# Mamba step size and its product with the inputs: computed on GpSimd between two of its dBu products instead of on VectorE

### What is the reference?

```python
def _mamba(x, wi, cw, cb, xpw, dw, db, Alog, Dp, wo):
    ...
    u = _silu(u)                                   # the inputs, after the convolution
    ...
    dt = jax.nn.softplus(jnp.einsum('blr,cr->blc', dt_in, dw) + db)   # the step size
    A = -jnp.exp(Alog)

    def step(h, inp):
        dt_t, B_t, C_t, u_t = inp
        dA = jnp.exp(dt_t[..., None] * A)
        h = dA * h + (dt_t * u_t)[..., None] * B_t[:, None, :]
        y = jnp.einsum('bcn,bn->bc', h, C_t)
        return (h, y)
    ...
```

### What does the change do?

The additions that make dt and the product du = dt x u leave VectorE's softplus block, which keeps the polynomial and the patch. GpSimd does them as `step_size(j + 1)`, after dBu of state 11 and ahead of dBu of state 12; `step_size(0)` runs before its first dBu. Ahead of dBu of state 10 GpSimd now waits for the patch of the next item instead of its du, and, as before, for `back(j - 2)`.

```diff
@@ VectorE, soften(j)
                 v.copy_predicated(ln[:, :, 0:n], small[:, :, 0:n], t).then_inc(patched, 1)
-                dve.wait_ge(patched, j + 1)
-                dve.wait_ge(d_read, 2 * j + 2)
-                v.tensor_tensor(dt[:, j % 2, :, 0:n], pos[:, :, 0:n], ln[:, :, 0:n], ALU.add).then_inc(dt_done, 1)
-                dve.wait_ge(dt_done, j + 1)
-                dve.wait_ge(u_gated, j + 1)
-                if j >= 2:
-                    dve.wait_ge(dBu_ready, DST * (j - 1))
-                v.tensor_tensor(du[:, j % 2, :, 0:n], dt[:, j % 2, :, 0:n], u[:, j % 2, :, 0:n], ALU.mult).then_inc(du_done, 1)
@@ GpSimd
+            def step_size(j):
+                l, at, n = item(j)
+                pool.wait_ge(patched, j + 1)
+                pool.wait_ge(d_read, 2 * j + 2)
+                g_.tensor_tensor(dt[:, j % 2, :, 0:n], pos[:, :, 0:n], ln[:, :, 0:n], ALU.add).then_inc(dt_done, 1)
+                pool.wait_ge(dt_done, j + 1)
+                pool.wait_ge(u_gated, j + 1)
+                if j >= 2:
+                    pool.wait_ge(dBu_ready, DST * (j - 1))
+                g_.tensor_tensor(du[:, j % 2, :, 0:n], dt[:, j % 2, :, 0:n], u[:, j % 2, :, 0:n], ALU.mult).then_inc(du_done, 1)
+
+            step_size(0)
             for g in range(NI * DST):
...
                 if k == 0:
                     pool.wait_ge(du_done, j + 1)
+                if k == 12 and j + 1 < NI:
+                    step_size(j + 1)
                 if k == 10:
                     if j + 1 < NI:
-                        pool.wait_ge(du_done, j + 2)
+                        pool.wait_ge(patched, j + 2)
                     if j >= 2:
                         pool.wait_ge(m_scaled, j - 1)
```

### Where does the old version spend its time?

One profiled execution on the slowest core, in us unless ns is written; L12 is line 12 of the kernel. 1 busy time (PEld: TensorE's weight loads), 2 busy tenths in 40 slices (PEclk: granted clock), 3 DMA queues, 4 the chain that ended last, 5 costly groups with the idle time before them and its releaser, 6 DMA issues. The chain is left out here.

```text
span 2294.2 us, 48929 instructions
## 1 busy us (share of the span) xinstructions
PE 1841.1 (80%) x19188; PEld 1363.6 (59%) x19188; DVE 1631.2 (71%) x2504; ACT 1325.2 (58%) x2658; POOL 1044.5 (46%) x811
## 2 busy tenths in 40 slices
PE   5888898888988767457747888788578699999998
PEld 3444444444443334344546777666577599999997
DVE  1699999999999993638385442226443489898897
ACT  3777777777777644013434444242355388888886
POOL 0477777777777780440005777400260033333332
PEclk8899999999999998558767999889687699999999
DMA  2434344444444440420025888500650231121000
GB/s 83 135 127 136 123 133 145 128 139 120 135 134 139 136 114 18 102 47 1 16 93 149 251 263 250 158 10 2 213 175 5 86 122 61 65 71 66 23 4 22
DMA packets 91864, 240.84 MB, mean 105 GB/s; under 512 B 16426, under 2 KB 39668, under 8 KB 89204
## 3 DMA queue, kind: packets, MB, share of 16 engines
q1 hardware_dynamic: 76612, 212.07, 29.4%
q0 software_dynamic: 9408, 18.93, 3.8%
q10 hardware_dynamic: 5616, 6.72, 0.9%
HBM read 222.36 MB, written 15.30 MB: 104 GB/s over the span
## 5 line engine op out<-in xcount | busy, mean ns | idle before, releaser
L885 POOL TENSOR_TENSOR dBu<-du,Bs 128x858 f32<-128x858 f32 (+1 forms) x240 | 589.4, 2457 | 231.9 <-DVE hst L809 103.5
L406 PE MATMUL py<-hst,ident 128*128 128x429 f32 (+1 forms) x960 | 418.3, 567 | 96.1 <-DVE hst L819 95.7
L809 DVE TENSOR_TENSOR_SCAN hst<-dA,dBu 128x858 f32<-128x858 f32 (+1 forms) x240 | 457.7, 1907 | 23.9 <-ACT dA L701 23.0
L701 ACT ACTIVATE dA<-dt,negA 128x416 f32<-128x416 f32 (+1 forms) x480 | 269.6, 596 | 183.1 <-DVE hst L809 182.1
L1877 POOL DMA_INDIRECT xi<-token_rows,take x152 | 149.3, 982 | 496.1 <-issue 488.5
L406 PEld LDWEIGHTS py<-hst,ident 128*128 128x128 f32 x960 | 185.8, 205 | 296.6 <-DVE hst L819 167.3
L2402 POOL TENSOR_TENSOR hm<-h,mw 128x264 f32<-128x264 f32 x128 | 90.3, 705 | 410.1 <-DVE h L2383 410.1
L819 DVE TENSOR_TENSOR hst<-hst,Cs 128x858 f32<-128x858 f32 (+1 forms) x240 | 246.8, 1028 | 0.0
L1972 ACT ACTIVATE eh<-ph,wb 128x128 f32<-128x128 f32 x480 | 136.4, 367 | 156.9 <-PE ph L1907 155.2
L2280 PE MATMUL pg<-hs,wh 128*128 128x68 f16 x6144 | 218.0, 194 | 6.4 <-issue 6.4
L2280 PE MATMUL pg<-xm,wi 128*128 128x68 f16 x6144 | 214.0, 195 | 4.9 <-issue 2.0
(11 more groups left out here) (391 smaller groups left out, 3322.1 us busy)
## 6 DMA issues: line engine op xcount, KB each, us to landing
wb<-sf_w SPq DMA_DIRECT2D x96, 514.0 KB, 4.7
Bs<-bc_rows SPq DMA_DIRECT2D x96, 429.0 KB, 4.6
Cs<-bc_rows SPq DMA_DIRECT2D x96, 429.0 KB, 3.5
mw<-route_weights SPq DMA_DIRECT2D x8, 2112.0 KB, 9.9
wb<-gf_w SPq DMA_DIRECT2D x24, 514.0 KB, 5.0
Bs<-bc_rows SPq DMA_DIRECT2D x24, 396.0 KB, 5.0
Cs<-bc_rows SPq DMA_DIRECT2D x24, 396.0 KB, 4.0
mb<-route_masks SPq DMA_DIRECT2D x8, 1088.0 KB, 5.9
```

The costliest lines, as they stand in the source:

```text
L406: return nc.tensor.matmul(out, weight, moving, **kw)
L701: last = a(o, by_seq(dt[:, j % 2, h, 0:n])[:, :, 1:S], ACT.Exp, scale=negA[:, l, h * DST + k:h * DST + k + 1])
L809: v.tensor_tensor_scan(hst[:, g % HR, 0:2 * n], dA[:, g % 2, 0:2 * n], dBu[:, g % 2, 0:2 * n], 0.0, ALU.mult, ALU.add).then_inc(h_ready, 1)
L885: g_.tensor_tensor(dBu[:, g % 2, 0:2 * n].rearrange("p (a n) -> p a n", a=2), du[:, j % 2, :, 0:n], Bs[:, q % NBS, k % BG, 0:n].unsqueeze( ...
```

### How fast was the old version?

| what | value |
|---|---|
| median of three executions | 2297.33 us |
| the profiled execution: time, span | 2296.18 us, 2294.2 us |
| VectorE busy over the span | 1631.2 us (71%) |
| GpSimd busy over the span | 1044.5 us (46%) |
| VectorE scan: count, busy, mean | 240, 457.7 us, 1907 ns |
| VectorE weighing: count, busy, mean | 240, 246.8 us, 1028 ns |
| GpSimd dBu: count, busy, mean, idle before | 240, 589.4 us, 2457 ns, 231.9 us |
| idle of VectorE before its scans | 23.9 us, of which 23.0 us until dA is ready |

### Faster or slower?

The edit hardly moved the run time (+0.5%).

The changed kernel takes 2305.82 us (median of 11 executions, 2301.17 to 2309.79). The kernel before, run beside it, takes 2294.31 us (11 executions, 2287.76 to 2299.43). The ratio is 1.005, with a 95% interval from 1.0036 to 1.0063: slower by 11.5 us.

A forecast was written before the change was run, and what follows sets the result against it. VectorE was taken to set the pace in the Mamba stage, its 29 us gain lost again to waits for dBu. A net loss of 8 us, plus 2 us for the first step size, gave 2306 us, range 2291 to 2319.

The forecast's parts named there:

- VectorE sets the pace of the Mamba stage: Mamba stage: scan and weighing fill VectorE; without dt and du it comes about 2.1 us earlier per item, 29 us in 14.
- the gain comes back as a wait for dBu: GpSimd's queue: dt and du ahead of dBu of state 12 delay its scan, returning the 2.1 us and a little more.
- the scan of state 12 comes 0.6 us later, without LSTM 1.0 us: Scan of state 12: nine items 0.6 us later, three without LSTM 1.0, two first near zero; 8 us in all.
- The first step size costs 2 us: Start of the stage, where everything waits for it: two operations of 1.9 us replace two of 1.05; 2 us.
- The other side: Without the broadcast operand dt and du take 1.6 us each on GpSimd, scan of state 12 comes 1.2 us earlier: 2282 us.
- The terms of the prediction: Whole kernel: 8 us from later scans of state 12 and 2 us from the first step size, forecast 2306 us.

### Why was the prediction right, and where its reasons were not?

The main cause of the slower time: the two operations taken off VectorE were worth 26.8 us, and on GpSimd they cost 38.8 us. With two writes of the same length in their place, 21.7 us of that cost is left: their place in GpSimd's queue ahead of the dBu of state 12, the product that VectorE's scan waits for. The other 17.2 us come from reading SBUF: GpSimd operations that read it and VectorE's weighing (the product of the scanned states with C) stop each other. The profiled executions show the same split where the change works, from the weighing of state 7 to the scan of state 12: 20.2 and 14.7 us, added up over the 13 items in which the kernels differ.

- *VectorE sets the pace of the Mamba stage, and dt and du are worth 2.1 us in each of 14 items, 29 us in all.* Right. With both operations left out from the third item on, the kernel took 2266.98 us beside 2293.74 us, 26.8 us less in 13 items.
- *The two operations stand ahead of dBu of state 12, GpSimd has only two buffers of lead, and so the gain comes back as a wait for dBu.* Right in the sum, wrong in the form, and this is the step that failed. It holds for the queue alone: with two writes of a constant of 1.96 us each in their place the kernel took 2288.64 us, 21.7 us above the kernel without them, and VectorE's idle time put down to dBu was 21.7 us. In the changed kernel itself that wait hardly shows; idle time before the scans grew by 3.5 us. The weighing grew by 34.2 us instead: it reads two SBUF tensors and stands still while a GpSimd operation that began first reads SBUF. In each of the 14 items one weighing is held by dt (2.28 us in place of 1.03 in an item with LSTM), and in 10 of them the next one by the dBu of state 12 (2.52 us); du, which begins after the first of these weighings, is held itself (2.69 us against 2.00 alone). Reading instead of writing costs 2305.82 less 2288.64, 17.2 us. The prediction used GpSimd's lengths beside a busy VectorE (2.3 to 2.5 us against 1.9 us alone) without asking what lengthened them. By the timelines it is the same exclusion in the other direction: before the change most dBu start 0.15 to 0.3 us after a weighing and end 1.5 to 1.9 us behind its end.
- *Beside an item with LSTM the scan of state 12 comes 0.6 us later, without LSTM 1.0 us.* Near. From the weighing of state 7 to that scan one item with LSTM took 15.42 us before and 15.75 after. Over the nine items with LSTM and a `back` the stretch grew by 0.33 us on average, over the three without LSTM by 1.17, and over the two first items, put at zero, by 0.5 and 0.26: 7.2 us in all, where the prediction had 8.
- *The first step size costs 2 us at the start of the stage.* Wrong. GpSimd's first dBu does start 2.0 us later, but the first scan starts at 80.27 us against 80.28: it waits for dA, ready last either way. ScalarE has other work until 78.8 us, and dt of the first item is ready by 68.5.
- *The other side: without a broadcast operand dt and du take 1.6 us each.* It did not happen: alone they take 2.00 us each, and on average 1.97 and 2.61 us.
- The terms of the prediction, 8 and 2 us on the 2297.33 us then known, give 2307 us, not 2306; the difference is small and unexplained.
- The measured 2305.82 us meets the predicted 2306 us in part by luck: 2306 stood 8.7 us above the three executions then known, and the kernel before came out 3 us lower in 11. The cost on GpSimd came out near as well (29, 8 and 2 us make 39 by the prediction's terms, 38.8 measured), because the lengths that it charged to the queue already held a part of the exclusion; with nothing read the queue cost 21.7 us.

Two added GpSimd additions in each of 14 items, which nobody waits for, placed in the kernel before where GpSimd stood idle, cost 37.4 us, and two writes of the same length there cost 1.4 us, within the uncertainty. So the exclusion needs no queue. It would also explain why the kernel before ran smoothly: a dBu of about 1.9 us and a scan of 1.93 us pair off, the scan has one SBUF input (dA lies in PSUM), and the weighing runs between them. The scans' time was taken by dBu already, so two more reading operations had to run against VectorE's other work. That last step is read from the timelines and was not tried by itself.

The Trainium skill, "SBUF — State Buffer", section "Who interferes with whom", says that a VectorE instruction with two SBUF inputs contends with a GpSimd instruction that reads SBUF, not with one that only writes, and that one with at most one SBUF input, outside the two-port modes, does not contend. These runs agree: the weighing at 2.28 us beside the addition and 1.03 us beside the write, the scan at 1.93 us beside either, and VectorE's product of an SBUF and a PSUM tensor, of the weighing's kind and size, at no more than 1.04 us beside 14 dBu of the kernel before. "GPSIMD Engine Reference" of the Trainium skill, section "8. Key points", calls VectorE about twice as fast for elementwise work; here it is 1.05 us against 2.00 us.

What stays open: where the change works, the profiled executions lose 7.2 us in 14 items, up to the last scan they lose 5.0 us, and the medians differ by 11.5 us. The stretch behind the last scan, where the kernels do the same work, took between 1426.1 and 1433.4 us over six profiled executions (one of each kernel), so a single pair of traces can't place the rest.

### What carries over to other kernels?

Before an elementwise operation goes from VectorE to GpSimd, count up to its whole time as taken from VectorE too (here 1.3 us of each 2.1 us, for additions that nothing waited for), unless VectorE then runs something with at most one SBUF input (here a scan with an operand in PSUM), and check whether other GpSimd work fills that time already. Look for the cost in the mean length of operations that the change did not touch, not only in idle time: here 34 us lay in longer weighings and 3.5 us in waits. To split such a loss, put an operation of the same length that reads nothing in its place, and in a second run leave it out.

### What did the runs show of the hardware that was not expected?

28 GpSimd additions of 2.1 us that nothing waits for slowed the kernel by 37.4 us, 1.3 us each, while the same GpSimd time spent on writes cost nothing measurable. The weighing stopped by a GpSimd operation is recorded as running (2.28 us, ending 0.91 us behind it), so the profile counts the stop as busy time of VectorE. An operation that was never moved can hold the other engine as well: the second long weighing of an item is held by dBu of state 12, not by du. A GpSimd write of 2236 f32 values per partition takes 1.96 us, about as long as an addition of 858.
